# First cross attention takes in constants, latents' norm, queries and output projection; the gate's x*sigmoid as one function

## The edit

The constants, the latents' two normalisations and their turning are moved into the first cross attention's block, between the context's first steps. The first weight tiles are reordered (K0, V0, K1, V1, then the two of Wq). The queries are made inside the first two units, from the unsplit weights and latents in one fp32 product in place of three passes. The output projection moves into the same block, batch by batch, with its weights split into the buffers of the key weights, and the sums of the last batch are split by head group. In the experts ScalarE computes Silu(1.702 x) in place of Sigmoid(1.702 x), VectorE's product with x goes, the 1 of (x_lin + 1) is added into the bias and the limits, and 1/1.702 stands in the last product.

```diff
-X0_WQ, X0_WK, X0_WV, X0_WO = 0, 2, 4, 6
+X0_K, X0_V, X0_Q, X0_WO = (0, 2), (1, 3), (4, 5), 6
...
-def constants(c, n0_col, n0_cols):
...
+                c.load_weight(sp, X0_K[0])
+                c.load_weight(sp, X0_V[0])
+                sp.dma_start(lat[:, 0, :], c.dram["ln_lat_g"]).then_inc(lat_ready, 16)
+                sp.dma_start(lat[:, 1, :], c.dram["ln_lat_b"]).then_inc(lat_ready, 16)
                 sp.dma_start(cos[:], c.dram["cos"]).then_inc(tables, 16)
                 sp.dma_start(sin[:], c.dram["sin"]).then_inc(tables, 16)
+                c.load_weight(sp, X0_K[1])
                 load(1)
-                for t in range(X0_WV, X0_WO):
+                c.load_weight(sp, X0_V[1])
+                for t in X0_Q:
                     c.load_weight(sp, t)
                 sp.dma_start(bias[:], c.dram["x0_bo"].partition_broadcast(P)).then_inc(bias_ready, 16)
                 for n in range(2, 4):
                     load(n)
-                for t in range(X0_WK + RAW, X0_WO + RAW):
+                for t in range(X0_WO, X0_WO + RAW):
                     c.load_weight(sp, t)
...
+                def lat_root_of(rnd):
+                    act.wait_ge(lat_var, rnd + 1)
+                    act.activation(lat_root[:], lat_mv[:, :, 1], ACT.Sqrt, bias=c.eps[:, 0:1]).then_inc(lat_rooted, 1)
...
+                act.wait_ge(c.const_ready, 1)
+                lat_root_of(0)
                 root_of(0)
-                root_of(1)
+                c.split_hi(act, X0_K[0], to=wk_hi[:, 0])
+                lat_root_of(1)
                 for half in range(2):
                     context_out(0, half)
-                c.split_hi(act, X0_WK + 1, to=wk_hi[:, 1])
-                for t in range(2):
-                    c.split_hi(act, X0_WV + t)
+                c.split_hi(act, X0_V[0], to=c.w_hi[:, 0])
+                act.wait_ge(lat_ready, 32)
+                for k in range(KC):
+                    act.wait_ge(xt_turned, 1)
+                    act.activation(xt[:, k, :], c.psum[:, BS + 2 + k // 2, T * (k % 2):T * (k % 2) + T], ACT.Identity,
+                                   scale=lat[:, 0, k:k + 1], bias=lat[:, 1, k:k + 1]).then_inc(xt_ready, 1)
+                root_of(1)
+                c.split_hi(act, X0_K[1], to=wk_hi[:, 1])
+                c.split_hi(act, X0_V[1], to=c.w_hi[:, 1])
                 for m in range(UNITS):
                     n = m // 2
...
                     for j in range(NT):
+                        if m == UNITS - 1:
+                            act.wait_ge(k_ready, TG * UNITS)
+                            c.split_hi(act, X0_WO + j, to=wk_hi[:, j])
                         values(m, j)
+                    if m < 2:
+                        queries(m)
                 for g in range(G):
                     high(0, g)
                 exps(UNITS - 1)
-                act.sem_inc(c.w_used, 2)
                 for t in range(2):
-                    c.split_hi(act, X0_WO + t)
+                    c.split_hi(act, A0_WQK + t, to=c.w_hi[:, c.slot(A0_WQK + t)])
...
+                def queries(half):
+
+                    for i in range(2):
+                        p = 4 * half + 2 * i + 1
+                        dve.wait_ge(q_ready, p + 1)
+                        dve.tensor_copy(q[:, p // 2, 1, :], c.psum[:, BS + p % 4, 0:T]).then_inc(q_swapped_out, 1)
+                    dve.sem_inc(c.lo_ready, 1)
...
+                dve.memset(c.eps[:], EPS).then_inc(c.const_ready, 1)
+                dve.wait_ge(c.x_loaded, 16)
+                lat_spread(0, c.x)
                 spread(0)
-                for p in range(1, 8, 2):
-                    dve.wait_ge(q_ready, p + 1)
-                    dve.tensor_copy(q[:, p // 2, 1, :], c.psum[:, p % 4, 0:T]).then_inc(q_swapped_out, 1)
-                spread(1)
+                lat_norm(0, c.x, c.a)
                 norm(0)
-                c.split_lo(dve, X0_WK, to=wk_lo[:, 0], hi=wk_hi[:, 0])
+                lat_spread(1, c.a)
+                c.split_lo(dve, X0_K[0], to=wk_lo[:, 0], hi=wk_hi[:, 0])
+                lat_norm(1, c.a, lat_a)
                 for half in range(2):
                     context_lo(0, half)
+                c.split_lo(dve, X0_V[0], to=c.w_lo[:, 0], hi=c.w_hi[:, 0])
+                spread(1)
                 norm(1)
...
+                    if m == 0:
+                        c.split_lo(dve, X0_K[1], to=wk_lo[:, 1], hi=wk_hi[:, 1])
+                        c.split_lo(dve, X0_V[1], to=c.w_lo[:, 1], hi=c.w_hi[:, 1])
                     if m >= 1:
                         add(m - 1)
...
+                for t in range(2):
+                    c.split_lo(dve, X0_WO + t, to=wk_lo[:, t], hi=wk_hi[:, t])
                 for g in range(G):
                     low(0, g)
+                dve.wait_ge(bias_ready, 16)
                 clamp(UNITS - 1)
                 add(UNITS - 1)
-                dve.wait_ge(bias_ready, 16)
                 for b in range(B):
                     dve.tensor_tensor(c.x[:, b, :], c.x[:, b, :], bias[:], ALU.add).then_inc(x_biased, 1)
-                for t in range(2):
-                    c.split_lo(dve, X0_WO + t)
                 for g in range(G):
                     divide(1, g)
+                c.split_lo(dve, A0_WQK, to=c.w_lo[:, c.slot(A0_WQK)], hi=c.w_hi[:, c.slot(A0_WQK)])
+                dve.wait_ge(x_biased, B)
                 for g in range(G):
                     low(1, g)
+                for b in range(B):
+                    dve.wait_ge(y_ready, b + 1)
+                    dve.tensor_tensor(c.x[:, b, :], c.x[:, b, :], c.psum[:, out_bank(b), :], ALU.add).then_inc(x_biased, 1)
                 dve.wait_ge(lo_ready, B * G)
-                dve.wait_ge(x_biased, B)
+                dve.wait_ge(x_biased, 2 * B)
 
             @block.tensor
...
+                def queries(half):
+
+                    t = X0_Q[half]
+                    pe.wait_ge(c.raw_ready[t % RAW], 16 * (t // RAW) + 16)
+                    pe.wait_ge(xt_ready, KC)
+                    if half == 1:
+                        pe.wait_ge(p_ready, HG)
+                    for i in range(4):
+                        w = slice(i * P, (i + 1) * P)
+                        for k in range(KC):
+                            mm = pe.matmul(c.psum[:, BS + i, 0:T], c.raw[:, t % RAW, k, w], xt[:, k, :], start=k == 0, stop=k == KC - 1)
+                        mm.then_inc(q_ready, 1)
+
+                def turn_latents():
+                    pe.wait_ge(lat_normed, 2 * B)
                     for k in range(KC):
-                        w = slice((p % 4) * P, (p % 4 + 1) * P)
-                        mm = three_passes(pe, c.psum[:, p % 4, 0:T], (c.w_hi[:, t % 2, k, w], c.w_lo[:, t % 2, k, w]),
-                                          (c.xt_hi[:, k, :], c.xt_lo[:, k, :]), k == 0, k == KC - 1)
-                    mm.then_inc(q_ready, 1)
...
+
+                    tokens = slice(b * P, (b + 1) * P)
+                    if b == 0:
+                        pe.wait_ge(c.lo_ready, X0_WO + 2)
+                        pe.wait_ge(v_out, NT * UNITS)
+                    for t in range(2):
+                        pe.wait_ge(lo_ready, G * b + t + 1)
+                        for k in range(KC):
+                            mm = three_passes(pe, c.psum[:, out_bank(b), :], (ot_hi[:, KC * t + k, tokens], ot_lo[:, KC * t + k, tokens]),
+                                              (wk_hi[:, t, k, :], wk_lo[:, t, k, :]), t == k == 0, t == 1 and k == KC - 1)
+                    mm.then_inc(y_ready, 1)
+
+                pe.wait_ge(consts, 3)
                 for half in range(2):
                     turn(0, half, BS + half)
-                pe.wait_ge(consts, 2)
                 for m in range(UNITS):
                     n = m // 2
                     for t in range(TG):
                         project_k(m, t)
+                    if m == 0:
+                        turn_latents()
                     if m >= 1:
                         outputs(m - 1)
                         if m == PER:
-                            sums(0)
+                            for g in range(G):
+                                sums(0, g)
                     if n + 1 < CHUNKS:
...
                         project_v(m, j)
                     if m == 0:
                         pe.wait_ge(ct_out, 4)
+                    if m < 2:
+                        queries(m)
                     scores(m)
+                sums(1, 0)
+                project(0)
                 outputs(UNITS - 1)
-                sums(1)
-
-        project_out(c, "x0", ot_hi, ot_lo, X0_WO, 2)
...
+                    act.activation(sig[:, q], glu[:, q], ACT.Silu, scale=ALPHA).then_inc(sig_ready, 1)
 
...
                     dve.wait_ge(lin_ready, s * 2 + 2)
-                    dve.tensor_scalar(lin[:, q], lin[:, q], LIMIT, -LIMIT, ALU.min, ALU.max).then_inc(lin_ok, 1)
```

(135 more changed lines are left out.)

15 lines of the change are left out of this document (7 added, 8 removed).

## The program it belongs to

```python
# first cross attention: x + L0_xattn(layernorm(x), ctx)
lat = layer_norm(latents, ln_lat_g, ln_lat_b)          # a second norm, with scale and shift
ctx = layer_norm(context, ln_ctx_g, ln_ctx_b)
q = (lat @ Wq).reshape(b, n, HEADS, DHEAD).transpose(0, 2, 1, 3)
k, v = jnp.split(ctx @ Wkv, 2, axis=-1)                # then by heads as q
k = apply_rope(k, cos[None, None], sin[None, None])
attn = jnp.clip(jnp.einsum('bhnd,bhsd->bhns', q, k) * DHEAD ** -0.5, -11.0, 11.0)
out = jnp.einsum('bhns,bhsd->bhnd', jax.nn.softmax(attn, axis=-1), v)
return out.transpose(0, 2, 1, 3).reshape(b, n, INNER) @ Wo + bo
...
# layer 0 experts (8, top 2)
x_glu = jnp.minimum(h[..., ::2], 7.0)
x_lin = jnp.clip(h[..., 1::2], -7.0, 7.0)
return x_glu * jax.nn.sigmoid(1.702 * x_glu) * (x_lin + 1.0)
```

## Baseline

| what | before |
|---|---|
| time, median of 3 runs | 2045.94 us (2045.42 to 2047.9) |
| the profiled execution | 2045.11 us, span 2043.4 us |
| TensorE (PE) busy | 1830.6 us, 90% of the span |
| VectorE (DVE) busy | 1307.7 us, 64% |
| ScalarE (ACT) busy | 908.0 us, 44% |
| TensorE busy, 0 to 17.3 us | 1.97 us |
| TensorE busy, 17.3 to 50 us | 20.53 of 32.7 us, granted clock 0.84 |
| TensorE busy, 50 to 580 us | 508.70 of 530 us, granted clock 0.99 |
| TensorE busy, 568 to 580 us | 0 us |

### Its profile

How to read it: one execution, slowest core, us unless ns; L and a number is a source line. 1 busy time by engine, 2 the same in 40 slices (tenths; PEclk the granted TensorE clock), 3 DMA queues, 4 the chain that set the end, 5 groups by cost and what they waited for, 6 DMA issues and landing times. The chain is left out here.

```text
span 2043.4 us, 37272 instructions
## 1 busy us (share of the span) xinstructions
PE 1830.6 (90%) x15780; PEld 1612.0 (79%) x15780; DVE 1307.7 (64%) x1637; ACT 908.0 (44%) x1340; POOL 182.5 (9%) x100
## 2 busy tenths in 40 slices
PE   4999999999956995999997998998699898889887
PEld 4888888888845875999996877887599886677775
DVE  5666667666557845878783436435578545687774
ACT  3343433343226432555552236226333444577764
POOL 0232222232210000000000000000200000000011
PEclk8999999999978996999997999999799998899998
DMA  5200000000021342555543100100255304587763
GB/s 211 94 22 22 12 22 12 22 15 8 1 98 73 124 165 81 190 185 185 185 164 110 40 22 13 42 11 3 88 170 180 124 1 153 178 288 263 273 256 125
DMA packets 38658, 216.28 MB, mean 106 GB/s; under 512 B 5344, under 2 KB 5600, under 8 KB 14832
## 3 DMA queue, kind: packets, MB, share of 16 engines
q1 hardware_dynamic: 37360, 205.76, 29.0%
q0 software_dynamic: 1152, 8.39, 1.1%
HBM read 213.61 MB, written 0.52 MB: 105 GB/s over the span
## 5 line engine op out<-in xcount | busy, mean ns | idle before, releaser
L149 DVE TENSOR_TENSOR w_lo<-raw,w_hi 128x2048 fp32r<-128x2048 f32 x116 | 264.6, 2291 | 101.8 <-ACT w_hi L141 95.4
L141 ACT CAST w_hi<-raw 128x2048 fp32r<-128x2048 f32 x114 | 216.1, 1908 | 214.8 <-PE psum L164 122.3
L162 PE MATMUL psum<-xt_hi,w_hi 128*128 128x256 f32 x848 | 247.7, 292 | 21.6 <-DVE w_lo L149 9.3
L163 PE MATMUL psum<-xt_lo,w_hi 128*128 128x256 f32 x848 | 244.6, 288 | 0.0
L164 PE MATMUL psum<-xt_hi,w_lo 128*128 128x256 f32 x848 | 244.3, 288 | 0.0
L162 PEld LDWEIGHTS psum<-xt_hi,w_hi 128*128 128x128 f32 x848 | 167.7, 198 | 25.5 <-issue 11.9
L163 PEld LDWEIGHTS psum<-xt_lo,w_hi 128*128 128x128 f32 x848 | 167.8, 198 | 0.3
L164 PEld LDWEIGHTS psum<-xt_hi,w_lo 128*128 128x128 f32 x848 | 167.4, 197 | 0.0
L1655 DVE TENSOR_REDUCE at_mx<-psum 128x2 f32<-128x512 f32 x128 | 79.6, 686 | 135.0 <-PE psum L1755 135.0
L162 PE MATMUL psum<-x_ct_hi,x_wk_hi 128*128 128x256 f32 x512 | 148.3, 290 | 4.2 <-DVE x_ct_lo L629 4.2
L163 PE MATMUL psum<-x_ct_lo,x_wk_hi 128*128 128x256 f32 x512 | 144.7, 283 | 0.0
(11 more groups left out here) (345 smaller groups left out, 4574.5 us busy)
## 6 DMA issues: line engine op xcount, KB each, us to landing
raw<-in_weights SPq DMA_DIRECT2D x174, 1024.0 KB, 4.9
x_raw<-in_ctx SPq DMA_DIRECT2D x32, 512.0 KB, 3.7
a_bv<-in_a_bv SPq DMA_DIRECT2D x1, 2048.0 KB, 7.2
x_cos<-in_cos SPq DMA_DIRECT2D x1, 1024.0 KB, 6.5
x_sin<-in_sin SPq DMA_DIRECT2D x1, 1024.0 KB, 8.6
residual<-in_x SPq DMA_DIRECT2D x1, 512.0 KB, 3.8
x_bias<-in_x_bo SPq DMA_DIRECT2D x2, 256.0 KB, 7.9
a_bias<-in_a_bo SPq DMA_DIRECT2D x2, 256.0 KB, 6.6
```

The lines of the kernel that those rows point to most:

```text
L141: act.copy(to, self.raw[:, first % RAW]).then_inc(self.hi_ready, 1)
L149: dve.tensor_tensor(to, self.raw[:, first % RAW], hi.bitcast(F32), ALU.subtract)\
L162: pe.matmul(out, lhs[0], rhs[0], start=first, stop=False)
L163: pe.matmul(out, lhs[0], rhs[1], start=False, stop=False)
```

## On the chip

Change in run time: -0.59%.

| what | before | after |
|---|---|---|
| time, median of 4 runs each | 2045.68 us (2045.32 to 2047.9) | 2034.36 us (2032.29 to 2036.08) |
| the profiled execution, span | 2045.11 us, 2043.4 us | 2034.38 us, 2032.7 us |
| VectorE busy | 1307.7 us | 1278.6 us |
| TensorE busy | 1830.6 us | 1835.6 us |

The changed kernel is 11.3 us faster, a ratio of 0.9941 with a 95% interval of 0.9926 to 0.9956. TensorE's busy time rose by 5 us, so the gain comes from idle time.

A forecast was written before the change was run, and what follows sets the result against it. TensorE was taken to bound the first cross attention's loop and nearly the whole expert stage, so only its idle time around them could pay: head 7.5 + tail 6 + gate 1 = 14.5 us, giving 2031.5 us, range 2023 to 2039.

The forecast's parts named there:

- The head: Start of the first cross attention: context no longer queues behind normalisation and queries, first clamp about 51; 7.5 us gained.
- The path before the queries: In the head: keys start near 21 us, rotation held until about 34, first values until 36.5.
- the price of the queries: In the head: 0.13 us per 128 columns, so 16 plain fp32 products of 256 columns take about 4 us.
- the values' product: In the head, after the first values start at 36.5 us: 5.5 us, before the first half of the queries.
- The forecast's strongest way to a slower end: In the head: queries cost 32 us, not 8, and chunk 1's late root delays the loop; about 2056 us, slower 0.04.
- The late root: In the head: latents' turning, four scaled copies, root and norm of chunk 1 hold rotation until about 34 us.
- The tail: End of the first cross attention: batch 0 projected while VectorE works, Wo splits earlier; residual complete near 588.3, 6 us gained.
- its 581: In the tail: time in us put for the last remainder, with Wo splits moved earlier and one Wqk split before it.
- The gate: Expert stage: one VectorE multiply of 0.69 us per step goes, 22.1 in all, hardly on TensorE's path; 1 us gained.

## Looking back

### Why the prediction had the total and missed its terms

The prediction was 2031.5 us, 14.5 us less, in a range of 2023 to 2039. The kernel took 2034.36, 11.3 less. The main cause of the gain is the end of the first cross attention: with that end put back as it was, the common wait of the sums with it, and all the rest of the change kept, the kernel took 2044.11 us, 9.75 us more by the medians, and in the traces 8.4 of it lies between the last unit and the next norm.

- **The head, forecast at 7.5 us gained, gave nothing in this pair of traces.** The rotation of the third unit starts at 82.19 us before and after. In three further executions with the same head it started 0.4 to 1.9 us earlier. The path before the queries was seen well: keys were to start near 21 us, rotation near 34 and values near 36.5, and they did at 22.0, 35.0 and 37.6. The step that failed is the price of the queries, 4 us for each half. Measured, half of the queries took 6.9 us (two copies 3.46 us apart cover two of its four blocks of 128 columns), 13.8 us in all and not 8. The first clamp came at 55.6 us where 51 was forecast, 2.9 of it by the queries. A smaller part is the values' product, forecast at 5.5 us: it took 7.4, with a granted clock of 0.50 from 37.5 to 41.6 us, after TensorE had stood idle for 4.8 us. In the second unit the queries were to take 4.5 us of the lead and took 7.6, their 6.9 and 0.6 in which the scores waited for VectorE's copy. With half of the query product left out the kernel took 2028.46 us, 5.9 less, and 7.0 less in the trace of the cross attention.
- **The price was wrong by a factor that the profile shows.** The row of the score product has 2048 instructions for 1024 products in the program (32 units, 32 each), so a plain fp32 product stands there twice. The 0.13 us per 128 columns that the prediction read is the price of one instruction; one product is 0.26 by the same reading, and 16 of 256 columns are 8 us. That is above the 6.9 measured, so the row, with only 32 rows of weights in each product and four of them abreast, is no exact price either. The row of the new query product shows 64 instructions for 32 calls in the program (matmul, busy us, mean ns):

```profile
L787 PE MATMUL psum<-x_o,raw 128*128 128x256 f32 x64 | 14.1, 379 | 0.0
```

- **A call of the new form costs more than the old three passes.** By the copies 3.46 us apart an instruction takes 0.216 us for 256 columns, 0.43 us a call. At 2.4 GHz, the clock granted there, 256 columns are 0.107 us, so a call costs four times that. The Trainium skill, in "FP8 and Floating Point Precision", section "TensorE Precision Notes", says that true FP32 makes four passes through the array; the trace agrees, with 0.43 us. The three passes of before, at 0.12 us each, cost 0.36 us a product: the new form has fewer instructions and more time. The forecast's strongest way to a slower end was a fourfold price of the queries; the price came out 1.7 times the guess.
- **The late root.** The prediction had the root of chunk 1 behind the latents' copies delay the rotation, and it did: VectorE waited 7.1 us for it. With the root taken first, the kernel took 2031.04 us, 3.3 less, about 3 in the trace. This was rightly counted.
- **The sums of batch 0, not in the forecast, gave 0.9 us.** Taken by head group, the first group's sums run under the second group's accumulation, and VectorE's first division in the middle of the loop starts at 310.64 us and not at 311.90. With the common wait put back, among the rest of the end, the run lost 1.7 us at that place.
- **The tail, forecast at 6 us, gave 8.3, and 9.2 with the way into the next block.** The prediction had the last remainder at 581 us, 1.4 us later than before and counted without any lead; it came at 576.9, or 577.8 on that count. The forecast's own parts, 4.49 us of Wo splits gone and 2.3 us of a Wqk split come, make 577.4 from the 579.6 of before, so its 581 stands 3.6 us above them without a reason. Putting the Wo splits back ahead of the divisions, with batch 0's product right behind the last outputs, cost 3.0 us by the medians and 3.2 in the trace. The projection of batch 0 under VectorE's divisions is the larger part: run behind them, it cost 5.25 us, and 5.5 in the trace. From the last remainder to the residual it was to be about 7 us and is 8.2, with the granted clock at 0.50 and 0.61 in its first stretches.
- **The gate, forecast at 1 us, gave nothing.** Alone on the kernel before it took 2046.41 us beside 2046.69, with VectorE 21.6 us less busy. TensorE is busy in all of the 250 us from 800 to 1050 with the old gate and with the new one, so it sets the pace there.

The terms were 7.5, 6 and 1 and came out as 0, 8.3 and 0. With 0.9 us from the sums of batch 0, 0.9 from the shorter way between the blocks and 0.6 that came between there and the gate's stage, whose cause is open, they make the 10.7 us between the two spans. That the total lay in the range is in good part luck: 8.5 us of forecast gain were missing, and 4.7 us that the forecast did not have made up for more than half of them.

### What to carry to other kernels

Before a row's mean is used as the price of an operation, divide its instruction count by the number of calls in the program: a call may be more than one instruction. Work that is taken from idle time ahead of a loop and put into a loop that TensorE fills costs its full length, so an earlier start of the loop is worth only the difference; here 7.6 us of lead at the first clamp fell to 0 one unit later. At a stage's end, ask which work of the idle engine needs only the first half of the results: one batch's projection under the other's division gave 5 us, moving splits off the busy engine's last stretch 3, and sums taken by head group in the middle of the loop 0.9. A sum of terms that lands in its range says little about the terms: compare the two traces at each border between stages.

### What the runs showed of the hardware

A plain fp32 product of 128 rows by 128 columns of weights with 256 columns streamed took 0.43 us at the full clock, as two instructions with two weight loads, where the three-pass form of rounded parts takes 0.36 (3 x 0.12). A transpose of fp32 data appears once for each call: the latents' turning has 8 calls and 8 instructions. Silu and Sigmoid each took 630 ns for 128x512. After 8.0 us of idle time (to 576.31 us) TensorE restarted at a granted clock of 0.50 in the kernel after, which these rows show (stretch, TensorE busy, clock, then the DMA's share and GB/s):

```profile
570.00:574.00 4.00, 0.00 (x0) 0.61 0.00 0
574.00:578.00 4.00, 1.69 (x4) 0.50 0.02 4
578.00:582.00 4.00, 4.00 (x12) 0.61 0.00 0
582.00:586.00 4.00, 2.35 (x11) 1.00 0.00 0
```

Half of 2.4 is 1.2 GHz, and full speed came back between 578 and 586 us. A batch's product at the granted clock of 1.00 took 5.6 us in the run with both projections behind the divisions, so by estimate some 2.6 of the 8.2 us are the price of the pause.
